# ScalarE writes residuals and a value bias into PSUM ahead of the products; orders and banks anew

## The diff under test

ScalarE copies the residual rows (for l0 the value bias too) into the PSUM bank of a product before TensorE adds the product there (`start=False` throughout). VectorE's residual sums and the tensor `y` go away: moments and normalised rows are read from the bank. In sa the query mask is multiplied into the reciprocal denominators (`keep_queries`) instead of the product. GpSimd's bias sum goes away. The opening fill now touches all eight banks. ScalarE gets 10 copies of 128x256, VectorE loses 8 sums and gets 4 multiplications of 128x8. The bank table and the order of work on TensorE, ScalarE, VectorE and GpSimd are new in all stages; the first key projection of ca, for one, stands between the scores of l0.

```diff
             def project_v(ph, t):
                 srcT = l0.normT if ph is sa else cT
                 for k in range(KT):
-                    last = mm(ps[:, ph.bank["v"][t], 0:D], srcT[:, k, tile(t)], w[ph.name]["v"][:, k, :], k == 0, k == KT - 1)
+                    last = mm(ps[:, ph.bank["v"][t], 0:D], srcT[:, k, tile(t)], w[ph.name]["v"][:, k, :],
+                              k == 0 and not ph.bias, k == KT - 1, shared=ph.bias)
                 last.then_inc(*ph.v_full.next(t))
...
             def project_out(ph, t, p, first=False):
-                last = mm(ps[:, ph.bank["out"][t], 0:D], ctxT[:, p, t, :], w[ph.name]["o"][:, p, :], first, not first)
+                last = mm(ps[:, ph.bank["out"][t], 0:D], ctxT[:, p, t, :], w[ph.name]["o"][:, p, :], False, not first, shared=True)
                 if not first:
                     last.then_inc(*ph.out_full.next(t))
...
             def down(t, f):
-                last = mm(ps[:, BANKS["ff"]["down"][t], 0:D], hidden[:, f, tile(t)], w2[:, f, :], f == 0, f == FT - 1)
+                last = mm(ps[:, BANKS["ff"]["down"][t], 0:D], hidden[:, f, tile(t)], w2[:, f, :], False, f == FT - 1,
+                          shared=True)
                 if f == FT - 1:
                     last.then_inc(*down_full.next(t))
 
             pe.wait_ge(zeros_ready, 1)
-            fill(START_FILL, 0)
+            for bank in range(8):
+                fill(1, bank)
+            fill(START_FILL - 8, 0)
...
-            pe.wait_ge(*l0.max_done.at(1, 1, 1))
+            pe.wait_ge(*l0.max_done.at(1, 1, 0))
             scores(l0, 0, 1)
             subtract_max(0, 1)
+            pe.wait_ge(loaded["ca_kv"], 16)
             pe.wait_ge(*l0.max_done.at(1, 0, 1))
+            project_half(ca, "k", 1)
+            pe.wait_ge(*l0.neg_low.at(1))
+            turn_neg(1)
...
             pe.wait_ge(loaded["wo_ca"], 16)
+            pe.wait_ge(*ca.out_seeded.at(0))
+            pe.wait_ge(*ca.ctxT_out.at(0, 0))
+            project_out(ca, 0, 0, first=True)
+            pe.wait_ge(*ca.acc_turned.at(0, 1))
+            pe.wait_ge(*ca.exp_done.at(1, 1, 1))
+            scores(ca, 1, 0)
             pe.wait_ge(*ca.ctxT_out.at(0, 1))
-            project_out(ca, 0, 1, first=True)
+            project_out(ca, 0, 1)
+            pe.wait_ge(*ca.clip_done.at(1, 1, 0))
+            attend(ca, 1, 1, 0, first=True)
             pe.wait_ge(*ca.exp_done.at(1, 0, 0))
-            scores(ca, 1, 1)
-            pe.wait_ge(*ca.ctxT_out.at(0, 0))
-            project_out(ca, 0, 0)
-            pe.wait_ge(*ca.clip_done.at(1, 0, 1))
-            attend(ca, 1, 0, 1, first=True)
-            pe.wait_ge(*ca.clip_done.at(1, 1, 1))
-            attend(ca, 1, 1, 1)
-            attend(ca, 1, 0, 0, first=True)
-            pe.wait_ge(*ca.clip_done.at(1, 1, 0))
-            attend(ca, 1, 1, 0)
-            pe.wait_ge(*ca.ctxT_out.at(1, 1))
-            project_out(ca, 1, 1, first=True)
+            attend(ca, 1, 1, 1, first=True)
+            pe.wait_ge(*ca.clip_done.at(1, 0, 0))
+            attend(ca, 1, 0, 0)
             pe.wait_ge(*ca.xn_done.at(0))
             turn_norm(ca, 0)
-            pe.wait_ge(*ca.ctxT_out.at(1, 0))
-            project_out(ca, 1, 0)
+            pe.wait_ge(*ca.clip_done.at(1, 0, 1))
+            attend(ca, 1, 0, 1)
             pe.wait_ge(loaded["w1"], 16)
             pe.wait_ge(*ca.xT_out_0.at(0))
             pe.wait_ge(*ca.xT_out_1.at(0))
             up(0, 0)
             up(0, 1)
+            pe.wait_ge(*ca.acc_turned.at(1, 1))
             up(0, 2)
             up(0, 3)
-            pe.wait_ge(*ca.y_done.at(1))
+            pe.wait_ge(*ca.out_seeded.at(1))
+            pe.wait_ge(*ca.ctxT_out.at(1, 0))
+            project_out(ca, 1, 0, first=True)
+            pe.wait_ge(*ca.ctxT_out.at(1, 1))
+            project_out(ca, 1, 1)
+            pe.wait_ge(*gelu_done.at(0, 3))
             up(0, 4)
-            pe.wait_ge(loaded["w2"], 16)
-            pe.wait_ge(*gelu_done.at(0, 0))
-            down(0, 0)
-            pe.wait_ge(*gelu_done.at(0, 3))
             up(0, 5)
             up(0, 6)
+            pe.wait_ge(loaded["w2"], 16)
+            down(0, 0)
...
+            def seed_v(t):
+                nc.scalar.copy(ps[:, l0.bank["v"][t], 0:D], first_rows[:, 0, :]).then_inc(*l0.v_seeded.next(t))
+
+            def seed_out(ph, t):
+                nc.scalar.copy(ps[:, ph.bank["out"][t], 0:D], resid[phases.index(ph)][:, t, :]).then_inc(*ph.out_seeded.next(t))
+
+            def seed_down(t):
+                nc.scalar.copy(ps[:, BANKS["ff"]["down"][t], 0:D], resid[3][:, t, :]).then_inc(*down_seeded.next(t))
...
+            act.wait_ge(loaded["first_rows"], 16)
+            seed_v(0)
             act.wait_ge(ones_ready, 1)
             act.wait_ge(*l0.v_full.at(0))
             evac_v(l0, 0)
+            seed_v(1)
...
+            act.wait_ge(resid0_ready, 1)
+            act.wait_ge(*l0.exp_done.at(1, 0, 1))
+            seed_out(l0, 0)
+            act.wait_ge(*l0.scores_full[1].at(1, 1))
+            exp(l0, 1, 1, 1)
+            seed_out(l0, 1)
+            exp(l0, 1, 1, 0)
             act.wait_ge(loaded["wo_l0"], 16)
             act.wait_ge(*l0.xnT_full.at(0))
             norm_columns(l0, 0)
...
             norm_columns(ca, 0)
+            seed_out(ca, 1)
+            act.wait_ge(*ca.acc_turned.at(1, 0))
+            act.wait_ge(*ca.xo_done.at(0))
+            seed_down(0)
             act.wait_ge(*up_full.at(0, 0))
             gelu(0, 0)
...
+            def keep_queries(t, p):
+                nc.vector.tensor_scalar(rden[:, t, p], rden[:, t, p], keep[:, t:t + 1], None, ALU.mult
+                                        ).then_inc(*sa.den_kept.next(t, p))
...
-            def residual(ph, t):
-                product, before = ps[:, ph.bank["out"][t], 0:D], resid[phases.index(ph)][:, t, :]
-                if ph.masked:
-                    done = nc.vector.scalar_tensor_tensor(y[:, t, :], product, keep[:, t:t + 1], before, ALU.mult, ALU.add)
-                else:
-                    done = nc.vector.tensor_tensor(y[:, t, :], product, before, ALU.add)
-                done.then_inc(*ph.y_done.next(t))
-
-            def moments(t, stats_done):
-                nc.vector.bn_stats(stats[:, t, :], y[:, t, :]).then_inc(*stats_done.next(t))
+            def moments(t, bank, stats_done):
+                nc.vector.bn_stats(stats[:, t, :], ps[:, bank, 0:D]).then_inc(*stats_done.next(t))
 
             def mean_var(t, mv_done):
                 nc.vector.bn_aggr(mv[:, t, :], stats[:, t, :]).then_inc(*mv_done.next(t))
...
             def norm_rows(ph, t):
-                nc.vector.tensor_scalar(xn[:, t, :], y[:, t, :], mv[:, t, 0:1], rstd[:, t:t + 1],
+                nc.vector.tensor_scalar(xn[:, t, :], ps[:, ph.bank["out"][t], 0:D], mv[:, t, 0:1], rstd[:, t:t + 1],
                                         ALU.subtract, ALU.mult).then_inc(*ph.xn_done.next(t))
...
-            def last_residual(t):
-                nc.vector.tensor_tensor(y[:, t, :], ps[:, BANKS["ff"]["down"][t], 0:D], resid[3][:, t, :], ALU.add
-                                        ).then_inc(*ff_y.next(t))
-
             def last_scaled(t):
-                nc.vector.scalar_tensor_tensor(xn[:, t, :], y[:, t, :], mv[:, t, 0:1], row("L1_xattn_g3"),
+                nc.vector.scalar_tensor_tensor(xn[:, t, :], ps[:, BANKS["ff"]["down"][t], 0:D], mv[:, t, 0:1], row("L1_xattn_g3"),
                                                ALU.subtract, ALU.mult).then_inc(*ff_scaled.next(t))
...
             dve.wait_ge(*l0.out_full.at(1))
-            residual(l0, 1)
-            dve.wait_ge(*l0.y_done.at(1))
-            moments(1, l0.stats_done)
+            moments(1, l0.bank["out"][1], l0.stats_done)
             dve.wait_ge(*l0.stats_done.at(1))
             mean_var(1, l0.mv_done)
             dve.wait_ge(*l0.mv_done.at(1))
             add_eps(1, l0.eps, l0.var_done)
...
             dve.wait_ge(*down_full.at(1))
-            last_residual(1)
-            dve.wait_ge(*ff_y.at(1))
-            moments(1, ff_stats)
+            moments(1, BANKS["ff"]["down"][1], ff_stats)
             dve.wait_ge(*ff_stats.at(1))
             mean_var(1, ff_mv)
...
-            def add_bv(t):
-                v = l0.v_ones[:, t, :, 0:DH]
-                nc.gpsimd.tensor_tensor(v, v, first_rows[:, 0, :].rearrange("p (h d) -> p h d", h=H), ALU.add
-                                        ).then_inc(*l0.bv_added.next(t))
```

More of the change, by code:

```diff
@@ L44 @@
 BANKS = {
[L45 to L55, removed]
+    "l0": {"q": (0, 7), "k": (6, 7), "v": (6, 7), "turn": (6, 3),
+           "max": {(0, 0): (0, 4), (0, 1): (0, 2), (1, 0): (0, 2), (1, 1): (4, 2)},
+           "scores": {(0, 0): (0, 6), (0, 1): (6, 4), (1, 0): (2, 4), (1, 1): (2, 6)}, "acc": ((0, 1), (1, 0)),
+           "out": (4, 5), "xnT": ((3, 2), (1, 7))},
+    "sa": {"q": (0, 1), "k": (4, 0), "v": (6, 0),
```

(127 more changed lines are left out.)

450 lines of the change are left out of this document (199 added, 251 removed).

## What the kernel has to compute

```python
# per batch entry: x, ctx are 256 x 256, 16 heads of 16, all f32
def attention_block(q_in, kv_in, res, W, eps, g, b):   # bias only in the first block (l0)
    Q, K, V = q_in @ Wq (+ bq), kv_in @ Wk (+ bk), kv_in @ Wv (+ bv)
    A = softmax(Q K^T / 4)     # l0: minus the row maximum; sa, ca: exp clipped to exp(-50)..exp(50)
    y = (A V) @ Wo (+ bo) + res                        # sa: (A V) is times a query mask
    return (y - mean(y)) / sqrt(var(y) + eps) * g + b
x1 = attention_block(x,  ctx, x)                       # l0
x2 = attention_block(x1, x1, x1)                       # sa
x3 = attention_block(x2, ctx, x2)                      # ca
y  = gelu(x3 @ w1 + b1) @ w2 + b2 + x3                 # ff, 1024 wide
out = layer_norm(y, g3, be3)
```

## Where the time went without the edit

| | |
|---|---|
| time, median of 3 runs | 90.95 us (90.8 to 100.56) |
| the profiled execution's own time | 90.89 us |
| its span, slowest core | 89.1 us (the cores: 88.0 to 89.1) |
| granted TensorE clock, by core | 0.984 to 1.000 |
| TensorE busy | 77.3 us, 87% of the span |
| VectorE busy | 53.5 us, 60% |
| ScalarE busy | 39.7 us, 45% |
| GpSimd busy | 21.3 us, 24% |
| chain that ended last | TensorE 53%, VectorE 19%, DMA 7%, ScalarE 7%, issue 6% |

### Profiler output for the unedited kernel

One profiled execution on the slowest core, in us unless ns is written; L12 is line 12 of the kernel. 1 busy time (PEld: TensorE's weight loads), 2 busy tenths in 40 slices (PEclk: granted clock), 3 DMA queues, 4 the chain that ended last, 5 costly groups with the idle time before them and its releaser, 6 DMA issues.

```text
span 89.1 us, 2118 instructions; the slowest of 8 cores (88.0 to 89.1 us)
## 1 busy us (share of the span) xinstructions
PE 77.3 (87%) x901; PEld 57.2 (64%) x901; DVE 53.5 (60%) x132; ACT 39.7 (45%) x64; POOL 21.3 (24%) x37
## 2 busy tenths in 40 slices
PE   4999978995999999999999979699976999999700
PEld 1365636664775889695867767376463898999500
DVE  1003679996036987408699998789999721073170
ACT  6002021308996312496957211974792375243100
POOL 6900000193000261700000540700005620036030
PEclk9999999999999999999999999999999999999999
DMA  0989999999997000000000000000000000001001
GB/s 8 320 142 194 135 257 297 343 377 319 386 313 276 7 0 4 7 0 0 0 7 0 0 0 7 0 4 0 7 0 0 0 0 0 7 0 54 5 0 59
DMA packets 2457, 7.88 MB, mean 88 GB/s; under 512 B 272, under 2 KB 528, under 8 KB 2064
## 3 DMA queue, kind: packets, MB, share of 16 engines
q1 hardware_dynamic: 2448, 7.75, 30.0%
HBM read 7.48 MB, written 0.26 MB: 87 GB/s over the span
## 4 chain that ended last, share of the span: by engine, by line
PE 53%; DVE 19%; DMA 7%; ACT 7%; issue 6%; POOL 2%; SPq 1%; POOLq 1%; DVEq 0%
PE ps L246 52%; DMA qk<-in_qk 7%; DVE rneg L740 7%; ACT probs L576 6%; DVE probs L758 4%; DVE acc L761 2%; PE ps L249 2%; DVE context L769 1%; SPq L237 1%; POOL resid_ff L1110 1%; DVE stats L786 1%; POOLq L160 1%; POOL rstd L1102 1%; POOL xg L1106 1%; DVE ca_q L735 1%
## 5 line engine op out<-in xcount | busy, mean ns | idle before, releaser
L576 ACT ACTIVATE probs<-ps 128x1024 f32<-128x1024 f32 x24 | 23.6, 1023 | 11.9 <-PE ps L246 11.8
L1102 POOL TENSOR_TENSOR rstd<-vare,neg_half 128x1 f32<-128x1 f32 x8 | 4.8, 601 | 46.9 <-DVE vare L792 46.9
L758 DVE TENSOR_SCALAR probs<-probs 128x1024 f32<-128x1024 f32 x16 | 10.8, 689 | 3.9 <-ACT probs L576 3.9
L740 DVE TENSOR_REDUCE rneg<-ps 128x4 f32<-128x1024 f32 x8 | 9.4, 1219 | 0.9 <-PE ps L246 0.8
L246 PEld LDWEIGHTS ps<-ca_normT,w 128*128 128x128 f32 x64 | 8.3, 191 | 0.8 <-issue 0.3
L605 ACT ACTIVATE hidden<-ps,wo_pack 128x128 f32<-128x128 f32 x16 | 5.5, 366 | 7.1 <-PE ps L246 7.0
L246 PE MATMUL ps<-ca_normT,w 128*128 128x128 f32 x64 | 8.7, 276 | 0.0
L246 PE MATMUL ps<-w,hidden 128*128 128x256 f32 x32 | 8.4, 380 | 0.0
L761 DVE STREAM_TRANSPOSE acc<-ps 128x256 f32<-128x256 f32 x12 | 5.3, 442 | 4.9 <-PE ps L246 4.8
L1106 POOL TENSOR_TENSOR xg<-xn,rows 128x256 f32<-128x256 f32 x6 | 5.1, 853 | 2.9 <-DVE xn L795 2.9
L246 PEld LDWEIGHTS ps<-w,hidden 128*128 128x128 f32 x32 | 5.4, 191 | 0.4
(11 more groups left out here) (93 smaller groups left out, 134.8 us busy)
## 6 DMA issues: line engine op xcount, KB each, us to landing
w<-in_L_xattn_w SPq DMA_DIRECT2D x2, 1024.0 KB, 16.5
rows<-in_rows SPq DMA_DIRECT2D x1, 1152.0 KB, 14.0
sa_in<-in_sa_in SPq DMA_DIRECT2D x1, 768.0 KB, 12.9
ca_kv<-in_ca_kv SPq DMA_DIRECT2D x1, 512.0 KB, 12.4
xq_pack<-in_xq SPq DMA_DIRECT2D x1, 386.0 KB, 3.5
ck<-in_ck SPq DMA_DIRECT2D x1, 384.0 KB, 5.8
wo_pack<-in_wo_l SPq DMA_DIRECT2D x1, 266.5 KB, 10.3
qk<-in_qk SPq DMA_DIRECT2D x1, 256.0 KB, 6.6
```

The lines of the kernel that those rows point to most:

```text
L576: nc.scalar.activation(probs[2 * t + kt][:, 2 * p:2 * p + 2, :], ps[:, at:at + 2, :], ACT.Exp, scale=SCALE).then_inc(*ph.exp_done.next(t, ...
L740: nc.vector.tensor_reduce(rneg[:, t, half, 2 * p:2 * p + 2, :], ps[:, at:at + 2, :].rearrange("p j (e n) -> p j e n", e=EO), AX.X, ALU.max ...
L758: nc.vector.tensor_scalar(at, at, CLIP_LO, CLIP_HI, ALU.max, ALU.min).then_inc(*ph.clip_done.next(t, kt, p))
L1102: nc.gpsimd.tensor_tensor(rstd[:, t:t + 1], vare[:, t:t + 1], neg_half[:, t:t + 1], ALU.pow).then_inc(*rstd_done.next(t))
```

## Expected

The prediction took TensorE to bound the kernel, with gains only where it idles between 12 and 84 us and in the tail: 0.45 + 0.7 + 0.3 + 0.8 = 2.25 us, from 90.95 to 88.7 us, range 87.5 to 90.6 us.

## Measured

Change in run time: -1.1%.

The changed kernel took 89.80 us (median of 4 runs, 89.72 to 90.04) against 90.94 us; the ratio is 0.989, with a 95% interval of 0.985 to 0.993. The forecast was 88.7 us: the way was right, the gain was half of the forecast one. The means of single executions of one kernel spread by up to 0.4 us, so a difference of 0.1 us between two kernels is at the limit of what can be read.

The account below looks back on a forecast made before the run.

Parts of the forecast that it names:

- TensorE bounds, and ScalarE's copies fit into its waits: Whole kernel: TensorE, busy 77.3 of 89.1 us, bounds it; ten ScalarE copies, 3.7 us in all, fit into ScalarE's waits.
- The tail: the missing sum and its gap, 0.45 us: Behind the last product: VectorE's forming of y, 0.42 us, and 0.04 us before the moments go away, saving 0.45 us.
- The key projection of ca in the wait of l0, 0.7 us: In l0: ca's key projection fills TensorE's 0.99 us wait for the row maxima; 0.7 us of it counted as gain.
- The norm of sa's tile 1: the missing sum takes 0.3 us off TensorE's wait of 0.68 us: At sa's tile 1 norm: the missing sum shortens TensorE's wait for normalised rows by 0.3 us, though PSUM reads may be slower.
- Ca and the start of ff, 0.8 us: TensorE idles 0.49 and 0.83 us there; four up projections ahead and tile 0's earlier norm turn save 0.8 us.

## Afterwards

### Why the prediction had the direction right and twice the gain

The changed kernel took 89.8 us against 90.94 us. It gained 1.1 us (ratio 0.989, interval 0.985 to 0.993) where 2.25 us were forecast; 89.8 us lies in the range of 87.5 to 90.6 us, but the gain is within the 2% to which the prediction gave 0.35, against 0.58 for more.

**The main cause.** The gain comes from three stretches, measured between points of equal work in the two traces: the wait for the row maxima in l0 (0.53 us), ca and the start of ff (0.60 us), and the tail behind the last product (0.63 us). It is halved because two stretches between them lost 0.83 us, where the forecast had nothing and a gain of 0.3 us: sa lost 0.36 us, and the stretch from the query projection of ca to its scores of tile 1, in which sa's tile 1 is normalised, lost 0.47 us. Put back alone in the changed kernel, the last stage's residual cost 0.59 us of mean core span (88.20 against 87.61, cores at full clock), the key projection of ca in the wait of l0 0.59 us (88.20), GpSimd's new order in sa, its scaled rows of both tiles behind the norm of tile 1, 0.44 us (88.05). Their sum, 1.62 us, is more than the 0.95 us by which the whole change shortened the cores, which fits the two losses.

**TensorE bounds, and ScalarE's copies fit into its waits.** Right. Ten copies of 0.38 us went into ScalarE's waits; TensorE is busy 77.4 us as before (77.3).

**The tail: the missing sum and its gap, 0.45 us.** The sum was right, the term too small: 0.63 us. GpSimd's root behind the variance fell from 0.72 to 0.55 us. With the residual back on VectorE it took 0.72 us again; then the rows that VectorE forms beside it read two tensors from SBUF instead of one.

**The key projection of ca in the wait of l0, 0.7 us.** Right in mechanism: 0.59 us by the kernel that takes it back. That kernel also showed a larger price that wasn't foreseen: a wait of 1.5 us at this point was followed by the lower clock on 3 of the 8 cores of the trace, 22 of 40 cores had a lower mean clock, and its time was 92.9 us.

**The norm of sa's tile 1: the missing sum takes 0.3 us off TensorE's wait of 0.68 us.** This step failed: the wait grew to 1.06 us. The rows themselves did come sooner, 2.04 us after VectorE could begin on the product against 2.42 us, though reading them from PSUM costs 0.125 us more; so the price of the sum was about right, and what stands before and beside the wait was left out. Two things of the change stand against it.

The first is the bank. A product that VectorE normalises in place holds its bank until the rows are out; before, the bank was free once the sum was taken. The scores of ca (tile 0, second half) need two pairs of banks beside the four of the first half: all eight. They no longer fit, and moved behind the wait for the rows. With this one sum back on VectorE and the scores ahead again, the cores took 87.66 to 87.70 us, the same as 87.61 us. With the sum back and the scores left behind, 88.51 us. So either the missing sum or the early scores saves 0.8 to 0.9 us, the banks don't allow both, and having swapped one for the other gains nothing.

The second is GpSimd's new order, which puts its sum of two bias rows (be2 and b2, for the last residual) beside these rows. In the kernel before, this order alone stretched the rows from 0.41 to 0.81 us, and the wait from 0.68 to 1.06 us. From the first scores of ca to those of tile 1 TensorE took, with each of the two orders of GpSimd (in brackets the mean core span):

| | GpSimd's order of before | GpSimd's new order |
|---|---|---|
| all else as before | 5.98 us (88.56) | 6.55 us (88.72) |
| all else as changed | 6.42 us (88.05) | 6.53 us (87.61) |

Either GpSimd's new order or the rest of the change lengthens this stretch by 0.4 to 0.6 us, and with one there the other adds 0.1 us at most. The kernel with the sum back and the scores ahead needed 6.57 us, as the kernel before does with GpSimd's new order; no run undoes both together. GpSimd's new order pays for itself in the changed kernel, as with the old one its rows lie over VectorE's work a little earlier, where a mask multiplication took 0.67 us for 0.18 us and TensorE lost 0.46 us.

**Ca and the start of ff, 0.8 us.** About right where it acts: from the first scores of ca's tile 1 to the last product the changed kernel is 0.60 us quicker. No run takes this part back alone.

**What the sum left out.** It added savings in three stages as if a lead were kept through the next. In sa 0.36 us were lost, though no term was set for it. GpSimd's order isn't the cause: from the first scores of sa to the query projection of ca the changed kernel took 15.86 us with either order. With the turn of tile 0 earlier, and VectorE's rows earlier too, the kernel was 0.63 us slower. What exactly loses the 0.36 us stays open. The traces show two things there that no run takes back alone: after the product of tile 0 GpSimd's root took 0.92 us beside a clip, where it took 0.55 us before, and VectorE's strand from the last accumulator of tile 0 to the columns for its output product took 2.21 us, against 1.47 us, with the new mask multiplications and a wait of 0.36 us before them in it.

### What to carry to other kernels

A sum fused into the accumulator saves its own time only where nothing else wants the bank: count for how long each bank is now held, and what that pushes behind a wait. When several orders change at once, look at what each engine does beside the critical instruction: here GpSimd's sum beside the normalised rows lengthened its stretch as much as the rest of the change did. Don't add savings of separate stages; follow the lead from one point of equal work to the next. And before taking work out of a wait of about 1 us on TensorE, look at the granted clock behind longer ones: the filler may be worth more for the clock than for its own time.

### What the runs showed of the hardware that I had not expected

- In some cores the granted clock fell to 0.50, that is 1.2 GHz, behind waits of 1.48 and 1.77 us, TensorE having been busy before; in the traces of these cores it stayed there for about 3 us. In the traces of the other kernels the longest waits between 12 and 82 us were 0.99 to 1.06 us, and the clock there was 1.00 on every core. The same wait of 1.49 us left another core at full clock, and what decides isn't shown: 22 of 40 core executions had a lower mean clock in the one kernel, 15 of 32 in the other. In the first, 16 cores with a mean clock near 0.98 took 89.74 us and 6 near 0.96 took 91.30 us, against 88.20 us. A long wait isn't the only road there: with the sum of sa's tile 1 back and the scores ahead, where the longest wait was 1.00 us, 11 of 64 cores had a lower mean clock too, in executions of which there is no trace.
- VectorE and GpSimd slow each other where both work in SBUF: a clip of 0.68 us took 1.21 us beside GpSimd's row scaling, normalised rows of 0.41 us from SBUF took 0.81 us beside a row sum (0.55 us where VectorE read PSUM), a row scaling of 0.73 us took 1.11 us beside clips, a root of 0.55 us took 0.93 us beside one.
- What ScalarE writes into a bank was added to only where TensorE's last write there had covered it. In the kernel whose output product stood in a bank last turned over 128 columns, part of the 256-column residual was lost; with a bank that the attention had written over 256 columns it was whole. The Trainium skill (PSUM — Partial Sum Buffer, "The four PSUM rules") says the same: other engines' writes leave the written-bits alone, and a product without the first flag overwrites where the bit is clear. The kernel's opening fill of all eight banks is there to set them; no run here leaves it out.
